# Attention steps written out, tokens loaded half a step earlier, the beginning on two queues, expert weights loaded step by step

## The edit

All hardware loops of the attention are replaced by straight code on each engine, and the parts for a ninth sequence, which nothing reads, are no longer made. `load_xT(b + 3)` is issued in the middle of step b; before, `load_xT(b + 2)` was issued at the start of step b. In the beginning the keys' half of the first spread, the constants, and the first half of the maxima move from SyncE's to ScalarE's queue. Instead of four transfers at the start, the experts' `w1` and `w2` are loaded one expert in each step on SyncE's queue. The mixer's three weight products move from before step 0 to after step 7, and their copies from VectorE to ScalarE. The last two pieces of the residual norm come one unit earlier, and GpSimd's small instruction after a wait in a loop is gone. The core of the diff:

```diff
-        def load_experts(eng, layer):
-            eng.dma_start(w1[:, :, 0:F], I["w1" + layer]).then_inc(experts_loaded, 16)
-            eng.dma_start(w1[:, :, F:F + FC], I["b1" + layer]).then_inc(experts_loaded, 16)
-            eng.dma_start(w1[:, :, F + FC:F + FC + D], I["b2" + layer].partition_broadcast(P)).then_inc(experts_loaded, 16)
-            eng.dma_start(w2[:], I["w2" + layer]).then_inc(experts_loaded, 16)
+        LOADED_A = 16 * (2 + 2 * E)
+
+        def load_expert(eng, e):
+            eng.dma_start(w1[:, e, 0:F], I["w1a"][:, e, :]).then_inc(experts_loaded, 16)
+            eng.dma_start(w2[:, e, :, :], I["w2a"][:, e, :, :]).then_inc(experts_loaded, 16)
+
+        def spread_half(eng, n, hf, buf, side):
+            dst, src, order = ((QP[buf], q_dram, Q_PART), (KP[buf], k_dram, K_PART))[side]
+            for part in range(PARTS):
+                if hf == 0:
+                    eng.wait_ge(parts_stored[part], 32 * n + 32)
+                for g in range(6):
+                    if order[g] == part:
+                        eng.dma_start(dst[g * HD:(g + 1) * HD, hf * HH:(hf + 1) * HH, :],
+                                      src[part].rearrange("(f h d) n -> f d h n", f=2, d=HD)[hf]).then_inc(parts_spread[hf][buf], 16)
...
 # SyncE
             spill_parts(0)
-            spread(0, 0, 0)
-            spread(0, 1, 0)
-            load_constants()
+            spread_half(sp, 0, 0, 0, 0)
+            spread_half(sp, 0, 1, 0, 0)
             spill_wait_reads(0, 0)
             spill_parts(1)
...
             spread(1, 0, 1)
             spread(1, 1, 1)
-            max_rows(0, 0, 0)
 
             def step(b, buf, prev=True, nxt=True):
-                if nxt:
-                    sp.wait_ge(v_projected, b + 1)
-                    load_xT((b + 2) % B, buf)
                 max_rows(b, 1, buf)
-                if nxt:
+                if b + 2 < B:
                     spill_wait_reads(b + 1, 1 - buf)
                     spill_parts(b + 2)
                     sp.wait_ge(exp_scores, UB * b + UB // 2)
                     spread(b + 2, 0, buf)
+                if b + 3 < B:
+                    sp.wait_ge(v_projected, b + 2)
+                    load_xT(b + 3, 1 - buf)
+                if nxt:
                     max_rows(b + 1, 0, 1 - buf)
+                    load_expert(sp, b + 1)
+                if b + 2 < B:
                     sp.wait_ge(exp_scores, UB * b + UB)
                     spread(b + 2, 1, buf)
...
             load_tokens(0)
+            sp.wait_ge(v_projected, 1)
+            load_xT(2, 0)
+            load_expert(sp, 0)
+            sp.dma_start(w1[:, :, F:F + FC], I["b1a"]).then_inc(experts_loaded, 16)
+            sp.dma_start(w1[:, :, F + FC:F + FC + D], I["b2a"].partition_broadcast(P)).then_inc(experts_loaded, 16)
             step(0, 0, prev=False)
-            with sp.Fori(0, 3) as i:
-                step(2 * i + 1, 1)
-                save_x1(2 * i, 0)
-                step(2 * i + 2, 0)
-                save_x1(2 * i + 1, 1)
-            step(7, 1, nxt=False)
-            save_x1(6, 0)
+            for b in range(1, B):
+                step(b, b % 2, nxt=b + 1 < B)
+                save_x1(b - 1, 1 - b % 2)
...
 # TensorE: the products for the mixer leave the place before step 0
-            pe.wait_ge(ucat_ready, 1)
-            mm(bank[2][:, 0:3 * R], wq1[:], vcat[:], start=True, stop=True)
-            mm(bank[3][:, 0:2 * R], wk1[:], wcat[:], start=True, stop=True)
-            mm(bank[4][0:2 * R + 1, 0:D], ucat[:], wo1[:], start=True, stop=True).then_inc(mixer_products, 1)
-            pe.wait_ge(mixer_weights, 1)
...
-                        if q == 1 and k == 1 and nxt:
+                        if q == 1 and k == 1 and b + 2 < B:
...
-            with pe.Fori(1, 3) as i:
-                step(2 * i, 0)
-                step(2 * i + 1, 1)
-            step(6, 0)
-            step(7, 1, nxt=False)
+            for b in range(2, B):
+                step(b, b % 2, nxt=b + 1 < B)
...
             gate_logits(7)
+            pe.wait_ge(ucat_ready, 1)
+            mm(bank[2][:, 0:3 * R], wq1[:], vcat[:], start=True, stop=True)
+            mm(bank[3][:, 0:2 * R], wk1[:], wcat[:], start=True, stop=True)
+            mm(bank[4][0:2 * R + 1, 0:D], ucat[:], wo1[:], start=True, stop=True).then_inc(mixer_products, 1)
             ranks(7)
+            pe.wait_ge(mixer_weights, 1)
...
 # ScalarE
             q_first(1)
-            load_experts(act, "a")
             q_second(1)
+            act.wait_ge(rows_cleared, 1)
+            act.wait_ge(ones_set, 1)
+            spread_half(act, 0, 0, 0, 1)
+            spread_half(act, 0, 1, 0, 1)
+            act.wait_ge(parts_spread[1][0], spread_count(0, 0))
+            for t, n in loads:
+                act.dma_start(t[:], I[n].partition_broadcast(P) if n in ROWS else I[n]).then_inc(const_loaded, 16)
+            for dst, n in small:
+                act.dma_start(dst, I[n]).then_inc(const_loaded, 16)
             nmt_copy(0, 0, bC)
+            act.wait_ge(negmax_ready, 1)
+            act.dma_start(m_dram[0], NMT[0][:]).then_inc(negmax_stored, 16)
+            act.wait_ge(negmax_stored, 16)
+            act.dma_start(QP[0][MROW:MROW + PARTS, 0:HH, :], m_dram[0].rearrange("(q h) n -> q h n", q=PARTS)).then_inc(negmax_spread[0], 16)
             act.wait_ge(const_loaded, n_const)
...
 # VectorE
-                            if prev and k >= 8:
-                                attention_norm(b - 1, o, k - 3)
+                            if prev and k in (7, 8):
+                                attention_norm(b - 1, o, k - 2)
```

More of the change, by code:

```diff
@@ L113, in sequence_stack_kernel @@
         junk = sb("junk", [P, 16])
-        pool_junk = sb("pool_junk", [P, 16])
         Xb = [sb(f"Xb{i}", [P, T, D]) for i in range(2)]
@@ L457, in _ @@
             load_xT(1, 1)
[L459 to L463, removed]
             def spill_parts(n):
@@ L534, in _ @@
             load_tokens(0)
-            step(0, 0, prev=False)
-            with sp.Fori(0, 3) as i:
-                step(2 * i + 1, 1)
-                save_x1(2 * i, 0)
-                step(2 * i + 2, 0)
-                save_x1(2 * i + 1, 1)
-            step(7, 1, nxt=False)
-            save_x1(6, 0)
-            spill_wait_reads(B, 0)
+            sp.wait_ge(v_projected, 1)
[3 more added lines that the diff above has]
+            sp.dma_start(w1[:, :, F + FC:F + FC + D], I["b2a"].partition_broadcast(P)).then_inc(experts_loaded, 16)
+            step(0, 0, prev=False)
+            for b in range(1, B):
+                step(b, b % 2, nxt=b + 1 < B)
+                save_x1(b - 1, 1 - b % 2)
             sp.wait_ge(x1_ready, B)
@@ L812, in step @@
                         if q == 1 and k == 8 and nxt:
-                            pe.wait_ge(rest_ready, 2 * b + 6)
+                            if b + 2 < B:
+                                pe.wait_ge(rest_ready, 2 * b + 6)
                             pe.wait_ge(sums_ready, QUADS * b) if later(b) else None
@@ L884, in down @@
                 last.then_inc(tile_out, 1)
-            pe.wait_ge(experts_loaded, 64)
+            pe.wait_ge(experts_loaded, LOADED_A)
             slot_transpose(0, 0, True)
@@ L1071, in _ @@
                         if e == 2:
-                            pe.wait_ge(experts_loaded, 16 * 7)
+                            pe.wait_ge(experts_loaded, LOADED_A + 16 * 3)
                             pe.wait_ge(bias_ready, 1)
@@ L1176, in step @@
                             nmt_copy(b, 1, bC)
-                        if q == 1 and k == 2 and nxt:
+                        if q == 1 and k == 2 and b + 2 < B:
                             q_first(b + 2)
@@ L1180, in step @@
                             o_copy(b, q - 1)
-                        if q == 1 and k == 6 and nxt:
+                        if q == 1 and k == 6 and b + 2 < B:
                             q_second(b + 2)
@@ L1212, in _ @@
             gate_exp(7)
+            act.wait_ge(mixer_products, 1)
+            A(wa[:], bank[2][:, 0:3 * R], Cp)
+            A(wb[:, 0:2 * R], bank[3][:, 0:2 * R], Cp)
+            A(uc[:], bank[4][0:2 * R + 1, 0:D], Cp).then_inc(mixer_weights, 1)
             act.wait_ge(table_ready, 1)
@@ L1230, in hidden @@
                 last.then_inc(gelu_ready, 1)
-            act.wait_ge(experts_loaded, 64)
+            act.wait_ge(experts_loaded, LOADED_A)
             slots(0, 0, True)
@@ L1384, in _ @@
                 if e == 2:
-                    act.wait_ge(experts_loaded, 16 * 7)
+                    act.wait_ge(experts_loaded, LOADED_A + 16 * 3)
                 if e >= 2:
@@ L1428, in _ @@
             g.memset(zeros[:], 0.0).then_inc(small_cleared, 1)
-            def after_wait(k):
-                g.tensor_tensor(pool_junk[:, k:k + 1], half[:, 0:1], half[:, 0:1], ALU.add)
             def parts(n):
@@ L1453, in scatter @@
                     pool.wait_ge(slots_ready, n + 1)
-                    if not isinstance(n, int):
```

(16 more changed lines are left out.)

## What the kernel has to compute

```python
q, k, v = split_heads(x @ Wq.T), split_heads(x @ Wk.T), split_heads(x @ Wv.T)     # 16 heads of 8
sim = jnp.einsum('bhid,bhjd->bhij', q, k) / math.sqrt(hd)                          # causal
sim_max = jnp.max(sim, axis=-1, keepdims=True)
exp_sim = jnp.exp(sim - sim_max)
attn = exp_sim / (jnp.sum(exp_sim, axis=-1, keepdims=True) + jnp.exp(denom_bias))
x = _layernorm(x + attention_out @ Wo.T + bo)
# then: the two best of 8 experts for each token (512 wide, gelu), a low-rank causal mixer
# ("tri" below), and a balanced assignment of 512 tokens to each of 8 experts
x = _layernorm(x + moe_top2(x)); x = _layernorm(x + mixer(x)); x = _layernorm(x + balanced_moe(x))
```

## The kernel as it stood

| | |
|---|---|
| time, median of 3 runs (lowest, highest) | 992.47 us (990.59, 994.59) |
| profiled execution: time, span | 995.72 us, 993.9 us |
| busy share of the span: PE, DVE, ACT, POOL | 76%, 59%, 45%, 38% |
| chain that ended last: PE, DVE, DMA, issue, SP's queue | 43%, 19%, 9%, 8%, 8% |
| DMA moved | 75.60 MB, mean 76 GB/s |

### One profiled run, no edit

The page is one execution under the profiler, slowest core; times in us unless marked ns, Lnnn a source line. Parts: engine busy times, 40 slices in busy tenths (PEclk is TensorE's granted clock), DMA queues, the critical chain, the costliest instruction groups (busy, mean ns, idle before and its releaser), DMA issues.

```text
span 993.9 us, 19517 instructions
## 1 busy us (share of the span) xinstructions
PE 755.3 (76%) x5370; PEld 460.7 (46%) x5371; DVE 587.9 (59%) x2091; ACT 446.4 (45%) x1092; POOL 374.5 (38%) x515
## 2 busy tenths in 40 slices
PE   2473999898989898986179999926666666887883
PEld 1231445453545354533169999923333322445562
DVE  6473758786878687834623333324455379788831
ACT  2002656565656465674046666612444501344331
POOL 6001223454545454466400000047776401234474
PEclk8556999999999999998579999966788979789897
DMA  6853333434343334331312222221322611111120
GB/s 166 163 94 53 67 47 67 77 79 79 76 87 66 75 79 86 69 72 44 97 49 64 66 65 63 66 75 43 124 78 79 234 53 54 43 54 49 48 68 29
DMA packets 79145, 75.60 MB, mean 76 GB/s; under 512 B 15636, under 2 KB 67864, under 8 KB 78776
## 3 DMA queue, kind: packets, MB, share of 16 engines
q1 hardware_dynamic: 69160, 55.40, 24.2%
q0 software_dynamic: 6656, 14.69, 5.0%
q10 hardware_dynamic: 3264, 4.74, 2.1%
HBM read 49.23 MB, written 25.56 MB: 75 GB/s over the span
## 4 chain that ended last, share of the span: by engine, by line
PE 43%; DVE 19%; DMA 9%; issue 8%; SPq 8%; POOL 8%; ACT 4%; DVEq 0%; POOLq 0%; ACTq 0%
PE bank L882 7%; PE bank L873 7%; DMA arena<-in_xT 5%; SPq L480 5%; PE bank L705 4%; PE bank L654 4%; DVE arena L2075 4%; POOL arena L1526 3%; PE bank L1033 3%; PE bank L678 3%; DVE M L1698 2%; DMA m_dram<-NMT 2%; DVE M L1699 1%; PE bank L655 1%; SPq L461 1%
## 5 line engine op out<-in xcount | busy, mean ns | idle before, releaser
L1172 ACT ACTIVATE arena<-bank 128x512 f32<-128x512 f32 x320 | 187.9, 598 | 170.2 <-PE bank L678 167.7
L654 PE MATMUL bank<-arena 96*128 96x384 bf16 (+3 forms) x512 | 146.2, 326 | 59.1 <-DMA arena<-k_dram 22.9
L1696 DVE TENSOR_REDUCE M<-bank 128x1 f32<-128x512 f32 x128 | 87.6, 689 | 101.4 <-PE bank L655 96.3
L1472 POOL TENSOR_SCALAR_AFFINE_SELECT arena<-arena 128x512 f32<-128x512 f32 (+1 forms) x160 | 83.5, 542 | 147.5 <-ACT arena L1172 147.2
L1526 POOL DMA_INDIRECT arena<-ys_dram,yrow x64 | 61.4, 959 | 177.9 <-DMA ys_dram<-arena 160.4
L678 PE MATMUL bank<-arena 128*128 128x384 bf16 (+3 forms) x512 | 122.2, 301 | 3.8 <-ACT arena L1172 3.4
L654 PEld LDWEIGHTS bank<-arena 96*128 96x128 bf16 x512 | 52.0, 102 | 148.8 <-issue 61.6
L1228 ACT ACTIVATE arena<-bank,arena 128x128 f32<-128x128 f32 x288 | 82.3, 368 | 47.3 <-PE bank L873 47.1
L655 PE MATMUL bank<-mask_a,identb 128*128 128x128 bf16 x512 | 103.3, 233 | 0.0
L705 PE MATMUL bank<-arena,Vaug 128*32 128x512 f32 (+3 forms) x1024 | 95.7, 448 | 0.7 <-ACT arena L1172 0.7
L882 PE MATMUL bank<-w,arena 128*128 x576 | 79.1, 281 | 0.4 <-DVE arena L1976 0.4
(11 more groups left out here) (275 smaller groups left out, 1360.4 us busy)
## 6 DMA issues: line engine op xcount, KB each, us to landing
arena<-q_dram SPq DMA_DIRECT2D x108, 64.0 KB
arena<-k_dram SPq DMA_DIRECT2D x108, 64.0 KB
arena<-xs_dram SPq DMA_DIRECT2D x72, 64.0 KB, 1.7
ys_dram<-arena SPq DMA_DIRECT2D x72, 64.0 KB, 1.6
xn_dram<-arena SPq DMA_DIRECT2D x8, 512.0 KB, 3.4
q_dram<-arena SPq DMA_DIRECT2D x27, 128.0 KB, 1.7
k_dram<-arena SPq DMA_DIRECT2D x27, 128.0 KB, 1.8
arena<-key_dram SPq DMA_DIRECT2D x12, 256.0 KB, 3.6
```

The source lines that it names most:

```text
L654: mm(bk[:, cols:cols + w], QP[buf][0:MROW, h, t * P:(t + 1) * P], KP[buf][0:MROW, h, 0:w], start=True, stop=False)
L1172: A(PR[:, q % 2, k, :], bank[2 + u % 2][:], ACT.Exp, scale=SCALE).then_inc(exps_ready, 1)
L1472: last = g.affine_select(out=x, in_=x, compare_op=ALU.is_ge, fill=0.0, base=0, pattern=[[0, int(x.shape[1])], [1, P]], channel_multiplier=-1)
L1696: last = v.tensor_reduce(M[:, 3, h:h + 1], bk[:], AX.X, ALU.max)
```

## Expected

The prediction took transfers to bound the beginning and TensorE the eight attention steps. Its terms, 28 + 8 + 4 + 2 + 2 = 44 us saved, gave 948 us, range 934 to 962.

## Timing with the edit

New time over old: 0.9601, so faster.

The kernel after takes 952.51 us (median of 4 runs, 950.01 to 954.83) against 993.53 us before (990.59 to 999.74), a ratio of 0.9601 with a 95% interval of 0.9563 to 0.9639: about 41 us less. The profiled execution spans 948.2 us against 993.9.

What follows compares the result with a forecast made beforehand.

Steps and rivals of the forecast that it cites:

- The beginning: Before step 0: weights out, spread on two queues, maxima stored earlier; scores start at 24 us, step 0 near 61, 28 us saved.
- The wait for tokens: Attention steps: TensorE idles 9.2 us in all waiting for tokens; the earlier load should save 8 us of it.
- The loop's turn: Attention steps: one turn of the loops idles TensorE 3.3 us and shows as 4.1 us of issue; 4 us saved.
- The ninth sequence: Attention steps: the unneeded projection for a ninth sequence goes, saving 2 us.
- The earlier residual norm: Attention steps: doing the residual norm earlier may give 2 us.
- The rival: Maxima's store queues behind token and weight loads; seven steps waiting half of 17.3 us add 60 us: 1008 us; slower 0.03.

## Looking back

### Why the prediction was right in its sum, and where its terms were off

The prediction was 948 us with a range of 934 to 962; measured were 952.5. The main cause of the 41 us is two separate savings. Step 0 starts 24.3 us earlier (65.28 instead of 89.60 us), and the eight steps up to the last sequence's first scatter are 18.7 us shorter, mainly because TensorE no longer waits for tokens. The sum was closer than its terms: the beginning gave 24.3 us for 28, the tokens 13.5 for 8, the residual norm nothing for 2, and step 0 became 1.2 us longer. That these misses cancel is luck.

**The beginning: right mechanism, 28 us forecast, 24.3 measured.** The forecast took the experts' weights out of the way, let the scores start at 24 us, kept 36 us for the maxima, and had their rows back before they ended, so that step 0 began at 61. With the weights' load alone moved behind the last step, and every queue as before, step 0 began at 75.97 us in the profiled run, the slowest of ten: 13.6 of the 24.3 us are the weights. That kernel's median time fell by 6.8 us (ratio 0.9904, 0.9865 to 0.9944). The other 10.7 us are the store of the maxima, issued 4.0 us earlier and 6.8 us shorter. ScalarE issues it right behind its copy of the rows; and the spread of the next sequence, behind which it had stood, is on the other queue and is issued 11.7 us earlier, as the constants are no longer ahead of it. The constants still stand ahead of the store, now on ScalarE's queue (issued from 34.10 to 52.55 us, the store at 54.98). Whether the queue or the earlier spread shortened the store was not measured.

Three terms were mis-sized. The scores started at 29.0, not 24: with the weights gone, the spread of sequence 0 still moves only 87 GB/s at a DMA share of 0.57, in this row of the kernel after (window, busy us of each engine, clock, DMA share, GB/s):

```profile
20.00:28.00 8.00, 0.00 (x0) 0.00 (x0) 0.00 (x0) 0.00 (x0) 3.14 (x3) 0.50 0.57 87
```

The forecast had set the 24 us without a row for how long the spread takes by itself. The second queue did not help: on one queue the scores started at 27.3 us. The Trainium skill, "DMA: Bandwidth & Descriptors", "Issuing engines are not separate DMA queues", says that transfers issued from several engines run on the same 16 DMA engines and that only issue time is saved; the 27.3 against 29.0 us agree. The small store is no test of this, since the spread ahead of it was issued earlier as well. The Trainium skill, "DMA: Bandwidth & Descriptors", "Rules for kernel authors", says that an outermost dimension of fewer than 16 confines a transfer to at most as many DMA engines; each spread transfer writes 8 partitions, and the share of 0.57 is near the estimate of 8 in 16 that follows. No run changed that shape.

The rows were not back before the maxima ended. After, TensorE's last matmul for the maxima ends at 61.38 us, and it waits 3.9 us for the rows (start, duration; in brackets the wait and its releaser):

```profile
61.07 0.31 PE L659 MATMUL bank<-mask_a,identb 128*128 128x128 bf16 x1
65.28 0.59 PE L658 MATMUL bank<-arena 96*128 96x512 bf16 x1 [3.89 <-DMA arena<-m_dram]
```

The store took 7.9 us. In one run with the first expert's weights and the biases moved away from beside it, it took 5.1 us, the wait was 0.5 us and step 0 began at 60.97 us. And the maxima took 32.4 us, not 36: the 36 us of the kernel before, 35.6 to 72.3, ended with 3.6 us for the mixer's products and the wait for them, which the change moves behind the steps. So a late start and an unforeseen wait were in part made up by a saving to which the forecast had given no price.

**The wait for tokens: right, but 8 us forecast and 13.5 measured.** The forecast priced it by TensorE's idle time, 9.2 us in all. With the token loads alone moved into the middle of the step and all loops kept, the kernel took 982.5 us against 996.7 (ratio 0.9867, 0.9821 to 0.9913), and steps 1 to 6 became 13.5 us shorter. The difference is mostly what follows the wait. In the kernel before TensorE's clock fell to the lower of its two levels, 1.2 GHz, at the wait of steps 1 and 3, and the work right behind it ran at half clock (0.55 granted from 143.8 to 147.6 us). In its chain (start, duration), the projection behind the wait of step 1 and that behind the wait of step 2, where the clock held:

```profile
143.90 1.95 PE bank L637 x2
145.85 1.70 PE bank L638 x2
...
193.70 1.12 PE bank L637 x2
194.83 0.86 PE bank L638 x2
```

Step 3 kept TensorE busy 45.4 us instead of 43.8 for the same 382 matmuls: the lost clock added 1.6 us to a wait of 1.9, and in step 1 it added 1.7. The last 1.0 us is in step 5, where TensorE then waited 2.4 us for VectorE instead of 3.3.

**The loop's turn: 4 us forecast, 4.0 measured, but only together with the tokens.** With the tokens early and the loops kept, step 5 took 50.40 us; after the whole change 46.41. Of the 4.0 us, 2.4 were waiting and 1.5 the clock, which fell behind this gap too (45.31 us busy). Writing the loops out alone gave nothing that the times show (ratio 0.9975, 0.9932 to 1.0017). In step 5 the gap of VectorE went, and the wait for tokens behind it took its place (50.85 us). The other steps from 1 to 6 were 7.8 us shorter in its profiled run, and step 7 was 5.4 us longer, where TensorE once stood still for 3.4 us without a releaser in the trace. The forecast added the loop and the tokens as if they were independent.

**The ninth sequence: 2 us forecast, about 2.6 left for it.** The change leaves out the projection for a ninth sequence, which stood in step 6. From step 6 to the first scatter of the last sequence 4.4 us were gained, of which the early tokens alone give 1.8 in step 6; the rest was not measured by itself.

**The earlier residual norm: 2 us forecast, nothing found.** Two pieces of the norm come one unit earlier. TensorE's waits for the normalized rows fell from 12.3 us in 7 times to 7.8 in one, but its waits for the maxima that VectorE takes two at a time rose from 1.1 to 6.3 us: the wait moved within VectorE's order. The steps with the old place of the norm and early tokens took 46.33 to 46.43 us, those with the new place 46.41 to 46.43.

**The rival, that the maxima's store would wait behind token and weight loads in each step, did not come.** No later step waited for the rows. In step 2 after, for one, the token load is issued at 182.48 us, the store at 187.07 and the read back at 189.65, and the weights follow at 189.93, behind both.

What stays open: with the token loads put back in the kernel after, the tokens landed 8.2 us after their issue and TensorE waited only 1.7 us, while in the kernel before with straight code alone they took 10.0 us and TensorE waited 8.7. No run tells why the same transfer was faster there. Nor is it known why step 0 takes 1.2 us longer after (41.03 against 39.84 us); its mean clock is 0.92 against 0.96.

### What to carry to other kernels

A small transfer on the way to the next stage should not stand behind a large spread: the 24 KB store took 15 us there, and 5 to 8 us on another queue with the spread issued earlier, while splitting the large spread itself over two queues gained nothing. Which of the two helped the store, the queue or the earlier spread, is not shown. A wait of 1.9 us on TensorE cost 3.5 where the clock fell behind it, so a wait should be priced by the step's length with and without it and not by its idle time. Where two waits end at about the same time, removing one shows little gain until the other is gone too: step 5 took 51.4 us with both, 50.6 and 50.4 with either one removed, and 46.4 after the whole change, with neither.

### What was not expected of the hardware

TensorE's clock fell to its lower level behind the token waits of 1.75 us (step 1) and 1.90 us (step 3) and held behind that of 2.03 us (step 2): the length of the wait alone didn't decide it. The turn of VectorE's loop left a gap of 4.3 us on that engine, in which nothing in the trace released it; with that loop alone written out the gap was gone.
